# A graph layer on one core: side loads of the gather stage begun apart, half of T computed earlier, and an addition moved into PSUM

## What was changed

The loads on the sync queue of the gather stage, begun all at once before, each wait now until a given number of groups has been added, and ScalarE scales the weights 30 groups later. In the last stage the matmuls of T's second half (`products(b, slot, 1)`) stand behind turn 1 of the chunks, where they stood behind the transposes of turn 2. The sum of x and h (`hx_sb`) is added to the scalars by a matmul with the identity into the same PSUM columns as the fold, and what is left of `finish`, the copy to `res`, goes from VectorE to ScalarE, behind its third copy of a block.

```diff
--- before.py
+++ after.py
@@ -760,35 +760,53 @@
 
             @block.sync
             def _(sp):
-                for c in range(EARLY, len(LOADS) - 1):
-                    load_records(sp, c)
+
+                def after(g):
+                    sp.wait_ge(q["G_added"], g)
                 wl = q["weights_loaded"]
+                load_records(sp, 2)
+                load_records(sp, 3)
+                after(16)
                 sp.dma_start(W110[:, :], wm110[:, 0, :]).then_inc(wl, 16)
                 for i in range(2):
+                    after(20 + 6 * i)
                     sp.dma_start(W0[i * M0:(i + 1) * M0, 0:HC, :],
                                  wu000[i * HC:(i + 1) * HC].rearrange("u v w -> v u w")).then_inc(wl, 16)
+                after(32)
+                load_records(sp, 4)
+                after(42)
                 sp.dma_start(W0[:, HC:C0, :],
                              wu000[2 * HC:M0].rearrange("u v w -> (u v) w").rearrange("(c p) w -> p c w", p=P)
                              ).then_inc(wl, 16)
                 for i in range(UL):
+                    after(50 + 4 * i)
                     sp.dma_start(W0[i * M1:(i + 1) * M1, C0:NC, :],
                                  wu110[i * C1:(i + 1) * C1].rearrange("c v w -> v c w")).then_inc(wl, 16)
+                after(70)
+                load_records(sp, 5)
+                after(80)
                 sp.dma_start(W1_in[0:M0, :, :], wu101.rearrange("u v w -> v u w")).then_inc(wl, 16)
+                after(90)
                 sp.dma_start(W1_in[M0:P, :, :], wu011).then_inc(wl, 16)
                 n_weights.append(6 + UL)
+                after(110)
+                load_records(sp, 6)
 
                 hv = h_dram.rearrange("(b p) f -> p b f", p=B)
                 for i in range(2):
+                    after(120 + 5 * i)
                     sp.dma_start(hb[i * M0:(i + 1) * M0, :, :].rearrange("p u n -> p (u n)")[:, None, :],
                                  h0t_dram[0:1, i * HC:(i + 1) * HC, :].rearrange("b u n -> b (u n)")[None, :, :]
                                  .broadcast_to([M0, 1, HC * B])).then_inc(hb_in, 16)
                 for f in range(2):
                     for i in range(UL):
+                        after(132 + 3 * (f * UL + i))
                         sp.dma_start(h1b[i * M1:(i + 1) * M1, f * C1 // 2:(f + 1) * C1 // 2, :, :].rearrange("p c k n -> p (c k n)")[:, None, :],
                                      h1t_dram[0:1, i * C1 + f * C1 // 2:i * C1 + (f + 1) * C1 // 2].rearrange(
                                          "b c k n -> b (c k n)")[None, :, :].broadcast_to([M1, 1, C1 // 2 * 3 * B])
                                      ).then_inc(h1b_in[f], 16)
                 for b in range(2):
+                    after(160 + 5 * b)
                     for r0, r1 in SPLITS:
                         sp.dma_start(hs[r0:r1, b, :], hv[r0:r1, b, :]).then_inc(hs_in[b], 16)
                     sp.dma_start(h0T_u[M0:P, b, :], h0t_dram[b, :, :]).then_inc(h0T_in[b], 16)
@@ -833,16 +851,16 @@
                     act.wait_ge(q["distances"], GT * (g + 1))
                     act.activation(O[:, slot, :, :], O[:, slot, :, :], ACT.Relu, bias=one[:, 0:1], scale=-1.0
                                    ).then_inc(q["one_hots"], 1)
-                    if g == 100:
+                    if g == 130:
                         act.wait_ge(q["weights_loaded"], 16 * n_weights[0])
                         scaled(W110[:, :], W110[:, :], C3 / np.sqrt(FAN_M))
-                    if g == 110:
+                    if g == 140:
                         scaled(W0[:, 0:C0, :], W0[:, 0:C0, :], 1 / np.sqrt(FAN0))
-                    if g == 120:
+                    if g == 150:
                         scaled(W0[:, C0:NC, :], W0[:, C0:NC, :], C3 / np.sqrt(FAN0))
-                    if g == 130:
+                    if g == 160:
                         scaled(W1[0:M0, :, :], W1_in[0:M0, :, :].rearrange("v u w -> v w u"), 1 / np.sqrt(FAN1))
-                    if g == 140:
+                    if g == 170:
                         scaled(W1[M0:P, :, :], W1_in[M0:P, :, :].rearrange("u v w -> u w v"), 1 / np.sqrt(FAN1))
 
             @block.tensor
@@ -943,17 +961,8 @@
 
 
 
-        AGG_AT, A0T_AT, SECOND_AT, FIRST_AT, GT_AT = 0, 1, 2, 4, 3
+        AGG_AT, A0T_AT, SECOND_AFTER, FIRST_AT, GT_AT = 0, 1, 1, 4, 3
         stored = [sem("stored0"), sem("stored1")]
-
-        def pipelined(eng, step):
-
-            loops = (NB - 2) // 2
-            with eng.Fori(0, loops) as i:
-                for slot in range(2):
-                    step(i * 2 + slot, slot, i * 2 + slot + 1)
-            for b in range(2 * loops, NB):
-                step(b, b % 2, b + 1 if b + 1 < NB else None)
 
         def from_second(eng, step):
 
@@ -993,6 +1002,7 @@
 
                 act.sem_inc(u["chunks_copied"], 2)
                 act.sem_inc(u["prepared"], 1)
+                act.sem_inc(u["scalars_ready"], 2)
 
                 act.sem_inc(u["rows_paired"], VF)
 
@@ -1035,6 +1045,12 @@
                     for r in rows:
                         pair(b, slot, r)
 
+                def finish(b, slot):
+
+                    act.wait_ge(u["out0_ready"], b + 1)
+                    act.wait_ge(u["res_stored"], b + 1)
+                    act.activation(res[:, slot, 0:M0], psO[0:B, slot, P:P + M0], ACT.Copy).then_inc(u["scalars_ready"], 1)
+
                 def step(b, slot, nxt):
                     for c in range(NQ):
                         act.wait_ge(u["chunks_transposed"], b * NQ + c + 1)
@@ -1046,6 +1062,8 @@
                             prepare(nxt, 1 - slot, 1)
                         if c == A0T_AT and nxt is not None:
                             prepare(nxt, 1 - slot, 2)
+                        if c == GT_AT - 1 and (not isinstance(b, int) or b > 0):
+                            finish(b - 1, 1 - slot)
                         if c == GT_AT - 1 and has(b + 2):
                             stage(b + 2, slot)
                         if c == GT_AT and has(b + 2):
@@ -1065,7 +1083,9 @@
                 all_pairs(0, 0, range(VA - VF))
                 stage(1, 1)
                 prepare(1, 1, 0)
-                pipelined(act, step)
+                step(0, 0, 1)
+                from_third(act, lambda b, slot: step(b, slot, b + 1 if has(b + 1) else None))
+                finish(NB - 1, (NB - 1) % 2)
 
             @block.tensor
             def _(pe):
@@ -1112,7 +1132,9 @@
                 def fold_sums(b, slot):
 
                     pe.wait_ge(u["sums_copied"], b + 1)
-                    pe.matmul(psO[0:B, slot, P:P + M0], sumT[:, slot, :], fold[:, :], start=True, stop=True
+                    pe.matmul(psO[0:B, slot, P:P + M0], sumT[:, slot, :], fold[:, :], start=True, stop=False)
+                    pe.matmul(psO[0:B, slot, P:P + M0], idn,
+                              hx_sb[:, bass.ds(b, 1), 0:M0].rearrange("p b f -> p (b f)"), start=False, stop=True
                               ).then_inc(u["out0_ready"], 1)
 
                 def step(b, slot):
@@ -1149,8 +1171,6 @@
                             prepare(nxt, 1 - slot, 2)
                         if c == GT_AT and has(b + 2):
                             prepare(b + 2, slot, 0)
-                        if c == SECOND_AT:
-                            products(b, slot, 1)
                         if nxt is not None and c == FIRST_AT:
                             products(nxt, 1 - slot, 0)
                         for ch in range(HC * c // (NQ + 1), HC * (c + 1) // (NQ + 1)):
@@ -1165,6 +1185,8 @@
                             for m in range(TQ):
                                 last = sum_chunk(PT[:, (c - 1) % 2, m, :], HC + (c - 1) * TQ + m)
                             last.then_inc(u["chunks_summed"], 1)
+                        if c == SECOND_AFTER:
+                            products(b, slot, 1)
 
                 for part in range(3):
                     prepare(0, 0, part)
@@ -1221,7 +1243,6 @@
             @block.vector
             def _(dve):
 
-                dve.sem_inc(u["scalars_ready"], 2)
 
                 def make_pairs(b, slot):
 
@@ -1262,21 +1283,11 @@
                                       prod[:, slot, :, WP:M1, :, :].rearrange("p k w i c -> p k w (i c)"),
                                       AX.X, ALU.add).then_inc(u["vsum_ready"], 1)
 
-                def finish(b, slot):
-
-                    at = bass.ds(b, 1)
-                    dve.wait_ge(u["out0_ready"], b + 1)
-
-                    dve.wait_ge(u["res_stored"], b + 1)
-                    dve.tensor_tensor(res[:, slot, None, 0:M0], psO[0:B, slot, None, P:P + M0], hx_sb[:, at, 0:M0], ALU.add
-                                      ).then_inc(u["scalars_ready"], 1)
-
                 def step(b, slot):
                     last = isinstance(b, int) and b == NB - 1
                     vector_products(b, slot, 0)
                     if not isinstance(b, int) or b > 0:
```

(2 more changed lines are left out.)

## The program it belongs to

```python
h = jnp.maximum(_layernorm(x, axis=-1), 0.0)
x = x + _L0_gnn_ref(h, edge_index, edge_attr_4, ...)
# in _L0_gnn_ref:
xj0, xj1 = _split(node_features[col])
m0, m1 = _tp(xj0, xj1, e0, e1, wm000, wm011, wm101, wm110)
d0, d1 = _lin(xj0, xj1, lm0, lm1)
agg = jax.ops.segment_sum(_merge(m0 + d0, m1 + d1), row, num_segments=N)
a0, a1 = _split(agg)
x0, x1 = _split(node_features)
u0, u1 = _tp(x0, x1, a0, a1, wu000, wu011, wu101, wu110)
ud0, ud1 = _lin(x0, x1, lu0, lu1)
return node_features + _merge(u0 + ud0, u1 + ud1)
# in _tp:
out0 = (jnp.einsum('eu,ev,uvw->ew', x0, y0, w000) + INV_SQRT3 * jnp.einsum('euk,evk,uvw->ew', x1, y1, w110)) / np.sqrt(fan0)
out1 = (jnp.einsum('eu,evk,uvw->ewk', x0, y1, w011) + jnp.einsum('euk,ev,uvw->ewk', x1, y0, w101)) / np.sqrt(fan1)
```

## Where the time went without the edit

| | |
|---|---|
| time, median of 3 runs | 1114.0 us (1113.8 to 1115.08) |
| profiled execution | 1113.31 us, span 1111.5 us, granted clock 0.979 |
| busy share of the span | PE 88%, PEld 79%, DVE 83%, ACT 65%, POOL 77% |
| gather stage, 500 to 600 us, busy in 100 us | PE 90.92, DVE 79.92, ACT 66.44, POOL 76.22; DMA share 0.66 |
| last stage, 860 to 960 us, busy in 100 us | PE 97.89, DVE 96.28, ACT 87.98, POOL 94.23; DMA share 0.95 |
| 210 to 250 us, DMA share | 1.18 and 1.12 in its two halves |

### One profiled run, no edit

The page is one execution under the profiler, slowest core; times in us unless marked ns, Lnnn a source line. Parts: engine busy times, 40 slices in busy tenths (PEclk is TensorE's granted clock), DMA queues, the critical chain, the costliest instruction groups (busy, mean ns, idle before and its releaser), DMA issues. The chain is left out here.

```text
span 1111.5 us, 25557 instructions
## 1 busy us (share of the span) xinstructions
PE 974.7 (88%) x8413; PEld 879.8 (79%) x8413; DVE 924.3 (83%) x1670; ACT 724.1 (65%) x2040; POOL 857.0 (77%) x705
## 2 busy tenths in 40 slices
PE   0499995687999888899899988987999999999997
PEld 0489995687998888888888888986777777777775
DVE  8999891766987787787888777875999999999998
ACT  4734222764776666667666665644888888888883
POOL 2178886777777777777777777774999999999995
PEclk9989998799999999999999999998999999999999
DMA  7033332999666666666666666664989999999991
GB/s 167 17 82 90 71 88 57 208 246 281 177 181 179 178 180 179 181 178 182 181 178 184 181 178 180 179 180 113 213 196 208 204 211 204 207 204 200 207 211 28
DMA packets 110812, 188.11 MB, mean 169 GB/s; under 512 B 62521, under 2 KB 80116, under 8 KB 110732
## 3 DMA queue, kind: packets, MB, share of 16 engines
q1 hardware_dynamic: 81292, 86.25, 36.4%
q0 software_dynamic: 29440, 100.86, 33.1%
HBM read 172.82 MB, written 14.21 MB: 168 GB/s over the span
## 5 line engine op out<-in xcount | busy, mean ns | idle before, releaser
L810 POOL DMA_INDIRECT Z<-table,idx x434 | 424.7, 978 | 134.5 <-issue 122.2
L860 PE MATMUL G_part<-Z,O 128*125 128x192 f32 x1736 | 456.4, 345 | 74.2 <-DVE G L894 51.2
L860 PEld LDWEIGHTS G_part<-Z,O 128*125 128x125 f32 x1736 | 260.2, 190 | 90.4 <-issue 79.0
L831 ACT ACTIVATE O<-node_numbers,rec_all 128x250 f32<-128x250 f32 x434 | 194.6, 496 | 185.3 <-PE G_part L861 184.2
L861 PE MATMUL G_part<-Z,O 128*125 128x96 f32 x1736 | 309.8, 260 | 0.0
L861 PEld LDWEIGHTS G_part<-Z,O 128*125 128x125 f32 x1736 | 306.2, 189 | 0.0
L1028 ACT ACTIVATE pairs<-agg,hs 125x64 f32<-125x64 f32 x784 | 197.2, 337 | 3.3 <-DMA hs<-h_dram 3.3
L1187 POOL TENSOR_TENSOR vector_pairs<-h1b,a_turned 128x1500 f32<-128x1500 f32 x50 | 154.8, 3118 | 27.1 <-PE psO L1129 12.2
L1196 POOL TENSOR_TENSOR prod<-prod 125x1536 f32<-125x1536 f32 (+1 forms) x50 | 152.6, 3054 | 11.4 <-DVE prod L1245 11.3
L834 ACT ACTIVATE O<-O,one 128x500 f32<-128x500 f32 x217 | 154.5, 712 | 7.1
L876 DVE TENSOR_TENSOR rv<-Z,rec_all 128x192 f32<-128x192 f32 x217 | 77.5, 357 | 91.5 <-DMA Z<-table,idx 89.7
(11 more groups left out here) (172 smaller groups left out, 1344.6 us busy)
## 6 DMA issues: line engine op xcount, KB each, us to landing
h1b<-h1t_dram SPq DMA_DIRECT2D x200, 187.5 KB, 5.5
hb<-h0t_dram SPq DMA_DIRECT2D x50, 500.0 KB, 6.3
Z<-table,idx POOLq DMA_INDIRECT x434, 3.5
table<-tab SPq DMA_DIRECT2D x25, 154.0 KB
hx_sb<-in_x SPq DMA_DIRECT2D x1, 1750.0 KB
h_dram<-h_sb SPq DMA_DIRECT2D x25, 70.0 KB
hs<-h_dram SPq DMA_DIRECT2D x25, 70.0 KB
out<-res SPq DMA_DIRECT2D x25, 70.0 KB
```

What stands on the lines that cost most here:

```text
L810: pool.indirect_dma_start(Z[:, slot, j, 0:TW], None, table, bass.IndirectOffsetOnAxis(ap=idx[:, t:t + 1], axis=0)).then_inc(gathered[slot] ...
L831: act.activation(O[:, slot, j, :], nodes[:, :], ACT.Abs, bias=rec_all[:, g * GT + j, 0:1], scale=-1.0).then_inc(q["distances"], 1)
L860: pe.matmul(to, of, Z[:, slot, j, 0:GW], start=j == 0, stop=False)
```

## A guess before measuring

After the change TensorE's own work was to bound the last stage's blocks. From 1114.0 us, 3.5 us off for the last stage and 2 us for the gathers gave 1108.5 us, range 1103 to 1113 us.

## Measured

Run time went down by 0.6%.

The changed kernel took 1108.1 us, median of 5 runs (1107.24 to 1108.99). Beside it the kernel before took 1115.08 us (5 runs, 1113.8 to 1117.21). The ratio is 0.994, 95% interval 0.9922 to 0.9959. The profiled execution took 1108.24 us with a span of 1106.4 us.

What follows compares the result with a forecast made beforehand.

Steps and rivals of the forecast that it cites:

- Two loops turn almost as slowly: Last stage, 13.36 us block: TensorE's own work, waiting 0.26 us for pairsT, and the loop where VectorE waits 0.50 us for T.
- VectorE's last sum would end about when T is ready: Last stage: T's second half ahead of 0.65 us of transposes, 0.22 us addition off VectorE; that loop falls some 0.5 us.
- The added matmul costs TensorE 0.15 to 0.2 us: Last stage, beside the fold: two more passes in a row on TensorE, 0.15 to 0.2 us a block.
- The last stage gives 3.5 us: Last stage: net gain of about 0.15 us a block, 24 times, 3.5 us.
- The gathers give 2 us: Gather stage: spread loads give back GpSimd's waits for a free slot, 3.4 us; some reappear, so 2 us.
- ScalarE could turn the gain into a loss: Last stage: addition and later third copy eat ScalarE's 0.91 us slack, TensorE held 0.15 us a block; 1117 us, slower side 0.08.
- DMA or GpSimd might allow no more: Last stage: where the DMA engines or GpSimd allow no more, the gain is less than 3.5 us; no chance given.

## Looking back

### Why the prediction was right, and where terms were off

The change is of two independent halves, and the last stage's half is itself a gain and a loss. The main cause of the gain is the reorder: with T's second half alone moved ahead of the third transposes, and nothing else changed, the kernel took 1106.17 us beside 1114.26 us, and a block 13.04 us instead of 13.37 us. The identity matmul gives most of that back: with it a block takes 13.26 us, and the full change without it took 1103.36 us where the full change takes 1108.1 us. The spread loads give the rest: alone they took the kernel to 1111.59 us beside 1114.26 us.

| kernel | mean period over 20 blocks, us | last stage, us | first to last gather issued, us |
|---|---|---|---|
| before | 13.37 | 346.4 | 557.8 |
| full change | 13.26 | 343.3 | 553.9 |
| spread loads alone | 13.37 | 346.0 | 555.5 |
| last stage alone | 13.26 | 343.8 | 557.1 |
| reorder alone | 13.04 | 338.7 | 556.9 |
| addition moved alone | 13.59 | 351.8 | 557.3 |
| full, no identity matmul | 13.04 | 339.0 | 554.0 |
| full, half of each load of h's scalars (hb) | 13.26 | 343.7 | 552.9 |

"Last stage" is the time from the first pairsT to the end of the span. Point by point:

1. *Two loops turn almost as slowly, TensorE's own work and the one through VectorE and T's second half.* Right. Before, TensorE waited 0.26 us a block for VectorE's pairsT. The reorder alone took that away and made the period 13.04 us with TensorE busy for 200 of 200 us, so TensorE's own work was 0.33 us under the old mean period. The forecast was 0.26 us and perhaps 0.07 us more, 0.33 us together.
2. *VectorE's last sum would end about when T is ready, so its wait would go.* This was wrong in the full change: VectorE still waited 0.51 us a block for T's second half, as before 0.50 us. The step took VectorE's lead for a gain; once TensorE sets the pace, whatever VectorE saves turns into waiting for TensorE. The lead was also smaller than the 0.22 us that the addition takes. A block without that wait is 13.36 - 0.50 = 12.86 us before and 13.04 - 0.16 = 12.88 us with the reorder alone, and 13.26 - 0.51 = 12.75 us in the full change: 0.1 us less. None of this entered the sum, as the sum was made from TensorE's side.
3. *The added matmul costs TensorE 0.15 to 0.2 us.* A little low: from the fold to the next chunks' weights it went from 0.36 to 0.58 us, 0.22 us, and without the identity matmul the period fell by 0.22 us. So the net was 0.33 - 0.22 = 0.11 us a block and not 0.15 us.
4. *The last stage gives 3.5 us.* It gave 3.1 us (346.4 to 343.3 us). Of these, 2.3 us come from 20 steady blocks and 0.7 us from the first three: from the first pairsT to VectorE's second products of the third block it took 41.1 us before and 40.4 us after. Those 0.7 us are not clearly the change's. With the last stage of before that stretch took 41.1 and 40.6 us in two kernels, with that of the full change 40.4, 40.8 and 40.7 us in three.
5. *The gathers give 2 us: 3.4 us of GpSimd's waits for a free slot, less some that reappear.* The term was low as a whole, and near in its own part for a wrong reason. The 3.4 us are four waits, and each holds the 0.30 us that pass ahead of any gather here, so only 2.2 us could be won. And none reappeared: the slowest gather landed after 6.6 us where it was 16.1 us. Too much was counted and then too much taken off, so that 2 us came near by luck.

   GpSimd's idle time ahead of its gathers was 132.3 or 132.4 us in the four kernels with spread loads and 134.2 to 134.5 us in the four without, 2.1 us apart. Most of it was lost in one place: from the 41st gather to the 61st the starts are 27.4 to 27.6 us apart with all loads at once and 25.5 to 25.9 us with them spread. The 28 gathers issued from 225 to 260 us landed after 12.7 us in the median, and after 3.5 us with the loads spread; VectorE and TensorE came late by it, and GpSimd waited for the slot. TensorE's clock may have had a part in it, which the runs do not tell apart. With all loads at once the granted clock of 250 to 270 us was 0.91, after the change 1.00. TensorE had stood idle for 2.66 us when two matmuls of 192 columns took 0.95 us at 258.17 us, on the lower of its two levels (1.2 GHz); at 253.13 us two such matmuls had taken 0.56 us on the upper one (2.4 GHz).

   From the first gather's issue to the last's the two sets of kernels differ by 3.2 us (means of 554.1 and 557.3 us). The 1.2 us beyond the idle time are in the gathers' own busy time, 422.1 to 424.4 us with spread loads and 424.0 to 424.7 us without. The two ranges overlap, and no cause is shown.
6. *ScalarE could turn the gain into a loss.* It lost what was foreseen: its third copy waits 0.51 us for the later transposes and it copies res in 0.22 us, and its wait at the block's end fell from 0.91 to 0.41 us. It did not reach zero, and the full change without its identity matmul, with the same copy on ScalarE, had the 13.04 us of the reorder alone. The price put on this case was 1117 us; 0.15 us lost in each of 24 blocks and 2 us won by the gathers would add up to 1114.0 + 3.6 - 2 = 1115.6 us.
7. *DMA or GpSimd might allow no more.* They did not bind. With half of each load of h's scalars the DMA share fell from 0.96 to 0.72 and the block stayed at 13.26 us, and without the identity matmul a block took 13.04 us at a DMA share of 0.97, with GpSimd busy for 193 us of 200 us. The Trainium skill, Perfetto Trace Analysis, section Identifying the Most-Contended Engine, says that the occupancy of the 16 DMA engines is a misleading measure of what binds. The two kernels with shares of 0.96 and 0.72 and the same period agree.

The total came closer than its terms. The profiled span fell by 5.1 us: the gather stage ended 3.0 us sooner (its gathers took 3.9 us less and began 0.9 us later), 1.0 us was lost again between the stages, where TensorE's clock was lower, and the last stage gave 3.1 us. The forecast had 2 us and 3.5 us. It also started from 1114.0 us, the median of 3 runs, where the kernel before took 1115.08 us beside the changed one; so a gain of 5.5 us was forecast and 7.0 us measured. That 1108.5 us met 1108.1 us so closely is partly luck.

On the gather stage, the Trainium skill, DMA: Bandwidth & Descriptors, section Queues, rings and completion order, says that each DMA engine takes turns between the queues that have work for it, a packet at a time. By that rule a gather shares an engine with the sync queue as long as that queue has a load left on it, however many loads those are. The traces agree as far as they go: from 240 to 260 us the gathers landed after 14.0 us in the median with all loads begun at once and after 3.6 us with them spread. No run here shows the order of packets.

### What to carry to other kernels

Before moving a small operation from one engine to another, ask which of the two sets the pace after the rest of the change. Here VectorE's 0.22 us addition sat ahead of a wait of 0.50 us for T, and the 0.22 us matmul that replaced it sat on TensorE, busy all of the time; done alone the move cost 0.33%, and it hid inside a net gain until the parts were run apart. Side loads beside a stream of gathers can be worth spreading even when the issuing engine looks busy all along, as its ring of slots turns a late landing into a stall: here 2.1 us of idle time went. When a wait is counted as time to be won, first take off the gap that every instruction of its kind has, here 0.30 us.

### What the runs showed of the hardware

- A matmul of 64 moving columns in f32 with a 125 x 125 stationary operand, added to the same PSUM columns right behind another, costs 0.22 us of TensorE's time (two passes), as much as VectorE took for the whole addition (0.22 us); on ScalarE the copy of 125 x 64 from PSUM also takes 0.22 us.
- Between the two stages TensorE idles about 2.6 us and then runs a few dependent matmuls. In the profile of before most of them ran at the faster level of its clock, 2.4 GHz (granted 1.00 in 756 to 763 us); in that of after the granted clock was 0.50, 1.2 GHz, from 759 to 766 us. The rows of the timeline, before and after:

```profile
761.86 0.48 PE L1082 MATMUL psA<-ident,a_repeated 125*128 125x125 f32 x3
762.70 0.54 PE L1085 MATMUL psA<-Gs,ident 125*125 125x160 f32 x2 [0.35 <-ACT vT L1012]
```

```profile
759.00 0.83 PE L1102 MATMUL psA<-ident,a_repeated 125*128 125x125 f32 x3
760.19 0.90 PE L1105 MATMUL psA<-Gs,ident 125*125 125x160 f32 x2 [0.36 <-ACT vT L1022]
```

From the last addition to G to the first pairsT it took 5.75 us before and 6.76 us after. It does not go with the change. In three of the eight kernels (before, the spread loads alone, the full change without its identity matmul) these matmuls took 0.48 and 0.54 us and the stretch 5.74 to 5.82 us; in the other five they took 0.83 and 0.90 us and the stretch 6.68 to 6.76 us. TensorE's idle time ahead of them was 2.58 to 2.65 us in all eight, and what decides between the levels is not shown. So one profiled execution can differ from another by 1 us here, over a third of the 2.6 us that either half of the change is worth.
